# Handovers between the stages of a two-layer transformer kernel reordered, and the second attention's key order changed

## The diff under test

Experts: the first weight is split after the first latent block is copied, the other three copies follow; the accumulators are split at the start of the first attention, which uses other banks meanwhile, and no longer at the end of the experts. First output stage: the first gates use another bank, the split of the next attended block is spread over two tiles, and score columns are read earlier. Qkv stage: the tables are loaded by GpSimd's queue, and weight halves are made in one run. Second attention: keys are sorted by width, widest first; six chunks of the next unit and not three go before a unit's rows, and the lead is 37 in place of 34; up to three maxima go ahead of the scores in each pair of steps. Second output stage: output weights, first block of attention outputs and inverse sums of the first two blocks are loaded and split during the last pair of heads, in the memory that q and k of even pairs held; sums of blocks 2 and 3 are inverted together; each following block is spread one tile earlier, and the products of a block's first tile wait group by group. The cut diff:

```diff
@@ stage_experts, scalar
-            for b in range(NB):
+            def latent(b):
                 act.wait_ge(xl_mm, b + 1)
...
+            latent(0)
             split(0, 0)
+            for b in range(1, NB):
+                latent(b)
...
             looped(act, EXPERTS // 2, body)
-            for b in range(NB):
-                act.wait_ge(down_done, EXPERTS * U)
-                act.activation(G.acch[:, b * TB:(b + 1) * TB], acc[b][:, :], ACT.Copy).then_inc(acc_hi, 1)
@@ stage_attend0, scalar
+            for b in range(NB):
+                act.activation(G.acch[:, b * TB:(b + 1) * TB], G.acc[b][:, :], ACT.Copy).then_inc(acc_hi, 1)
@@ stage_output0
-            return {0: 0, 1: 2, 2: 6, 3: 0}.get(n, 0 if n % 2 else 2)
+            return {0: 4, 1: 2, 2: 6, 3: 0}.get(n, 0 if n % 2 else 2)
...
-                if b + 1 < NB and k == 2:
-                    attended(b + 1, range(NC))
+                if b + 1 < NB and k in (1, 2):
+                    attended(b + 1, (2 * k - 2, 2 * k - 1))
@@ stage_qkv: the tables' loads move from sync to gpsimd
-            weights.high(act, 0, NC)
+            weights.high(act)
             squares(0, 0)
-            weights.high(act, NC, NC + 1)
             squares(0, 1)
-            weights.high(act, NC + 1, None)
...
-            weights.low(dve, 0, NC)
+            weights.low(dve)
@@ Plan
-        self.keys, gap = [], len(wide) / (len(narrow) + 1)
...
+        self.keys = sorted(keys, key=lambda k: -(k[2] - k[1]))
@@ stage_attend1
-    LEAD = 34
+    LEAD = 37
...
-            sequence += chunks[:3] + late + chunks[3:]
+            sequence += chunks[:6] + late + chunks[6:]
...
-                return min(even, 14 + 8 * (p + 1)) if isinstance(i, int) and i == 0 else even
+                return min(even, 17 + 8 * (p + 1)) if isinstance(i, int) and i == 0 else even
...
-                        ahead = len(events) // 2 if j + 2 < steps else len(events)
+                        ahead = min(MB, len(events)) if j + 2 < steps else len(events)
@@ stage_attend1, vector, last pair
+                    if last and u == 2 * NB - 2:
+                        for n in range(2):
+                            half = slice(n * 2 * D, (n + 1) * 2 * D)
+                            dve.wait_ge(w_hi, n + 1)
+                            dve.tensor_tensor(G.out_wl[:, half], wraw[:, 2 * n:2 * n + 2, :].rearrange("p c n -> p (c n)"),
+                                              raw(G.out_wh[:, half]), ALU.subtract).then_inc(w_lo, 1)
...
+                        dve.wait_ge(den_in, 16)
+                        dve.reciprocal(dn[:, :], dn[:, :]).then_inc(rden, 1)
                     if last and u == 2 * NB - 1:
                         onehots()
                         chosen()
...
+                        dve.wait_ge(z_in, 32)
+                        dve.wait_ge(clear, 2)
+                        tokens.done(dve.tensor_copy(G.out_zh[0:H0, :, :], z[:, :, :]))
+                        tokens.done(dve.tensor_tensor(G.out_zl[0:H0, :, :], z[:, :, :], raw(G.out_zh[0:H0, :, :]), ALU.subtract))
@@ stage_output1, tensor
             spread(0)
-            spread(1)
-            weights.ready(pe, 0)
...
-                if k == 1 and b + 2 < NB:
-                    spread(b + 2)
+                if k == 0 and b + 1 < NB:
+                    spread(b + 1)
```

More of the change, by code:

```diff
@@ L541, in stage_experts @@
     t_done, h_done, hh_done, hl_done, down_done = (G.sem("ex_" + n) for n in ("t", "h", "hh", "hl", "down"))
-    acc_hi, acc_lo, sums = G.sem("ex_acc_hi"), G.sem("ex_acc_lo"), G.sem("ex_sums")
+    sums = G.sem("ex_sums")
     U = 2 * NB
@@ L560, in stage_experts @@
         acc = [G.ps[b] for b in range(NB)]
+        G.acc = acc
+        QUERIES_AT = tuple(range(4, 4 + 2 * len(queries.pieces), 2))
         gate = [G.ps[NB + k] for k in range(2)]
@@ L677, in body @@
                         split(i, k // U + 1)
-                    if last and k < len(queries.pieces):
-                        queries.high(act, k, k + 1)
+                    if last and k in QUERIES_AT:
+                        queries.high(act, QUERIES_AT.index(k), QUERIES_AT.index(k) + 1)
             looped(act, EXPERTS // 2, body)
-            for b in range(NB):
-                act.wait_ge(down_done, EXPERTS * U)
-                act.activation(G.acch[:, b * TB:(b + 1) * TB], acc[b][:, :], ACT.Copy).then_inc(acc_hi, 1)
         @block.gpsimd
@@ L748, in body @@
                     hidden(i, k)
-                    if last and k < len(queries.pieces):
-                        queries.low(dve, k, k + 1)
+                    if last and k in QUERIES_AT:
+                        queries.low(dve, QUERIES_AT.index(k), QUERIES_AT.index(k) + 1)
             looped(dve, EXPERTS // 2, body)
[L753 to L756, removed]
 def stage_attend0(nc, G, I):
@@ L897, in _ @@
             chain = Chain(dve, link)
+            for b in range(NB):
+                cols = slice(b * TB, (b + 1) * TB)
+                dve.wait_ge(acc_hi, b + 1)
+                dve.tensor_tensor(G.accl[:, cols], G.acc[b][:, :], raw(G.acch[:, cols]), ALU.subtract).then_inc(acc_lo, 1)
             chain.done(dve.memset(zz[:, :], 0.0))
@@ L1315, in _ @@
                 b, k = t // BT, t % BT
+                if b >= 1 and k == 3:
+                    score_columns(b - 1)
                 total(t)
@@ L1498, in _ @@
         def _(pool):
+            for k, n in enumerate(("cos32", "sin32")):
+                pool.dma_start(cs[k], I[n].rearrange("(t p) d -> p t d", p=P)).then_inc(tab_in, 16)
+            for k, n in enumerate(("q_gamma", "k_gamma")):
+                for m in range(2):
+                    pool.dma_start(gam[:, k, m, :], I[n][m, :].partition_broadcast(P)).then_inc(tab_in, 16)
             pool.memset(vs[:, :, :, HD:2 * HD], 1.0).then_inc(ones_done, 1)
@@ L1639, in stage_attend1 @@
         q, k = [G.q0, M.sb("q", [P, 2, T], F32R)], [G.k0, M.sb("k", [P, 2, T], F32R)]
-        v = M.sb("v", [P, 2, NT, 2, 2 * HD])
+        v0_at = nc.sbuf_base
+        v = [M.sb(f"v{par}", [P, NT, 2, 2 * HD]) for par in range(2)]
+        wraw = nc.alloc_sbuf_tensor_at("l1_wraw", [P, NC, D], F32, offset=v0_at)
         pt = nc.alloc_sbuf_tensor_at("l1_pt", [P, PR, 2, TB], F32, offset=G.qw_at)
@@ L1987, in body @@
                             rows(*at)
+                        if last and u == NB + 1 and j < 4:
+                            half = slice(j // 2 * 2 * D, (j // 2 + 1) * 2 * D)
+                            act.wait_ge(w_in, 16)
+                            act.wait_ge(av_mm, (PAIRS - 1) * KEYS)
+                            act.activation(G.out_wh[:, half], wraw[:, j:j + 2, :].rearrange("p c n -> p (c n)"),
+                                           ACT.Copy).then_inc(w_hi, 1)
                 if last:
@@ L1996, in _ @@
             chain.done(dve.memset(edges[:, :], 0.0))
-            for m in range(BT):
-                last = dve.tensor_copy(mrow[:, m, :], edges[:, 0:2 * HD])
-            chain.done(last)
+            chain.done(dve.tensor_copy(mrow[:, :, :].rearrange("p m n -> p (m n)"), edges[:, 0:BT * 2 * HD]))
             dve.tensor_copy(edges[:, BANK:BANK + P], G.lower[:, :])
@@ L2087, in body @@
                             ranks(NT // 2 + position(u, j) // 7)
+                    if last and u == 2 * NB - 2:
+                        for n in range(2):
+                            half = slice(n * 2 * D, (n + 1) * 2 * D)
+                            dve.wait_ge(w_hi, n + 1)
+                            dve.tensor_tensor(G.out_wl[:, half], wraw[:, 2 * n:2 * n + 2, :].rearrange("p c n -> p (c n)"),
+                                              raw(G.out_wh[:, half]), ALU.subtract).then_inc(w_lo, 1)
+                        dve.wait_ge(av_mm, (PAIRS - 1) * KEYS)
+                        none = before[:, P - 1:P].to_broadcast([P, 2 * TB])
+                        for out in (G.out_zh, G.out_zl):
+                            dve.tensor_copy(out[:, :, :].rearrange("p b n -> p (b n)"), none).then_inc(clear, 1)
+                        dve.wait_ge(den_in, 16)
+                        dve.reciprocal(dn[:, :], dn[:, :]).then_inc(rden, 1)
                     if last and u == 2 * NB - 1:
@@ L2155, in stage_output1 @@
     den_in, rden, rden_out, z_done, gath = (G.sem("o1_" + n) for n in ("den_in", "rden", "rden_out", "z", "gath"))
-    o_in, z_in, r_in, stored = ([G.sem(f"o1_{n}{k}") for k in range(2)] for n in ("o_in", "z_in", "r_in", "stored"))
+    r_in, stored = ([G.sem(f"o1_{n}{k}") for k in range(2)] for n in ("r_in", "stored"))
+    o_in, z_in = [G.sem(f"o1_o_in{b}") for b in range(1, NB)], G.sem("o1_z_in")
     R.out_stored = stored
+    wh, wl, zh, zl = G.out_wh, G.out_wl, G.out_zh, G.out_zl
     with ExitStack() as stack:
         M = Memory(nc, stack, "o1_")
[L2160 to L2166, removed]
+        dn = M.sb("dn", [P, 2 * H0 * TB // P])
+        o = [G.out_o, M.sb("o", [P, NC, TB])]
+        z = M.sb("z", [H0, 2, TB])
```

(79 more changed lines are left out.)

98 lines of the change are left out of this document (53 added, 45 removed).

## The computation

```python
xn = layernorm(x)                      # x: 2048 tokens x 512
x = x + linear_attention0(xn) + experts0(xn)   # 16 experts, 8 of them per token
xn = layernorm(x)
x = x + attention1(xn) + routed1(xn)   # routed1: a block on the 256 best-scored tokens

def attention1(x):                     # 16 heads of 32, causal, window 1024
    q, k, v = heads(x @ w_qkv)
    q, k = rotary(rmsnorm(q) * q_gamma), rotary(rmsnorm(k) * k_gamma)
    mask = (q_idx >= k_idx) & (q_idx - k_idx <= 1024)
    attn = softmax(where(mask, q @ k.T / sqrt(32), -1e30))
    return (attn @ v) @ w_out
```

## The kernel as it stood

| what | value |
|---|---|
| measured, median of 3 | 1728.38 us |
| profiled execution, its own time | 1730.25 us |
| its span | 1728.5 us |
| TensorE busy (matmul) | 1568.6 us, 91% |
| VectorE busy | 1026.2 us, 59% |
| ScalarE busy | 714.2 us, 41% |
| GpSimd busy | 444.2 us, 26% |
| mean granted TensorE clock | 0.955 |
| GpSimd mask of a key tile (L1927) | 192 times, mean 408 ns |
| ScalarE exponential (L1952) | 288 times, mean 809 ns |

### Its profile

How to read it: one execution, slowest core, us unless ns; L and a number is a source line. 1 busy time by engine, 2 the same in 40 slices (tenths; PEclk the granted TensorE clock), 3 DMA queues, 4 the chain that set the end, 5 groups by cost and what they waited for, 6 DMA issues and landing times. The chain is left out here.

```text
span 1728.5 us, 23289 instructions
## 1 busy us (share of the span) xinstructions
PE 1568.6 (91%) x7008; PEld 1077.0 (62%) x7008; DVE 1026.2 (59%) x2751; ACT 714.2 (41%) x1202; POOL 444.2 (26%) x656
## 2 busy tenths in 40 slices
PE   5998999998899989699878989999998976899898
PEld 4887888886656766577644445555554434647484
DVE  5453666665455535789867666666667745485121
ACT  5533665655553323233324445555554542016010
POOL 0000777775100323323311112222221122130000
PEclk9999999999999999799959899999999997999899
DMA  4002212221001323367792404404403006524200
GB/s 165 1 1 80 101 67 100 78 89 49 13 25 55 122 79 122 89 175 194 199 284 106 104 7 108 87 29 110 107 23 91 9 14 217 173 95 195 97 1 12
DMA packets 101257, 158.74 MB, mean 92 GB/s; under 512 B 12836, under 2 KB 63780, under 8 KB 93608
## 3 DMA queue, kind: packets, MB, share of 16 engines
q1 hardware_dynamic: 96936, 147.87, 28.0%
q0 software_dynamic: 1920, 5.51, 1.1%
q10 hardware_dynamic: 2304, 4.20, 0.7%
HBM read 114.67 MB, written 42.87 MB: 91 GB/s over the span
## 5 line engine op out<-in xcount | busy, mean ns | idle before, releaser
L1952 ACT ACTIVATE l_pt<-banks 128x1024 f32<-128x1024 f32 (+3 forms) x288 | 218.0, 809 | 187.3 <-PE banks L1833 186.6
L2017 DVE CUSTOM_DVE_ANT_0 stage<-banks,l_edges 128x384 f32<-128x384 f32 (+3 forms) x384 | 202.3, 542 | 123.1 <-issue 119.9
L1870 PE MATMUL banks<-l_pt,l_v 128*64 128x512 f32 (+3 forms) x1152 | 230.6, 523 | 1.3 <-POOL l_pt L1927 1.3
L697 POOL TENSOR_TENSOR ex_hl<-ex_h,ex_hh 128x512 fp32r<-128x512 f32 x128 | 165.3, 1296 | 85.1 <-ACT ex_hh L665 84.9
L1926 POOL TENSOR_TENSOR l_turn<-l_before 128x2 f32<-128x2 f32 x192 | 39.7, 207 | 438.1 <-ACT l_pt L1952 432.2
L731 DVE SCALAR_TENSOR_TENSOR ex_rw<-banks,ex_wb 128x512 f32<-128x512 f32 x128 | 88.5, 691 | 86.8 <-PE banks L75 86.7
L1870 PEld LDWEIGHTS banks<-l_pt,l_v 128*64 128x64 f32 x1152 | 71.8, 141 | 108.4 <-issue 93.5
L2020 DVE TENSOR_REDUCE l_mx<-banks 128x1 f32<-128x384 f32 (+1 forms) x208 | 113.1, 544 | 36.6 <-PE banks L1811 36.4
L665 ACT ACTIVATE ex_hh<-ex_h 128x512 fp32r<-128x512 f32 x128 | 80.9, 632 | 111.5 <-DVE ex_h L739 111.5
L1811 PE MATMUL banks<-k,q 96*128 96x384 f32 (+3 forms) x296 | 99.0, 419 | 22.9 <-DVE l_mx L2017 9.5
L73 PE MATMUL banks<-ex_xlh,ex_wh 128*128 128x512 f32 x256 | 103.9, 406 | 9.0 <-DVE ex_rw L731 5.7
(11 more groups left out here) (392 smaller groups left out, 3426.9 us busy)
## 6 DMA issues: line engine op xcount, KB each, us to landing
ex_wb<-gates_by_expert SPq DMA_DIRECT2D x16, 1024.0 KB, 4.8
layer_v<-qkv_vs SPq DMA_DIRECT2D x16, 512.0 KB, 3.2
layer_qk<-qkv_yh SPq DMA_DIRECT2D x32, 256.0 KB, 3.7
layer_qk<-qkv_yl SPq DMA_DIRECT2D x32, 256.0 KB, 4.0
l_v<-layer_v SPq DMA_DIRECT2D x8, 1024.0 KB, 16.2
ex_ws<-ew_in SPq DMA_DIRECT2D x16, 384.0 KB, 5.0
l_q<-layer_qk SPq DMA_DIRECT2D x12, 512.0 KB, 7.9
l_k<-layer_qk SPq DMA_DIRECT2D x12, 512.0 KB, 13.5
```

The lines of the kernel that those rows point to most:

```text
L697: pool.tensor_tensor(hl[:, k % RING, :], h[:, k % RING, :], raw(hh[:, k % RING, :]), ALU.subtract).then_inc(hl_done, 1)
L1870: last = pe.matmul(bank[h * 2 * HD:(h + 1) * 2 * HD, (qa - b * BT) * P:(qz + 1 - b * BT) * P], v[:, par, kt, h, :], pt[:, step_part(b, j), ...
L1952: act.activation(pt[:, step_part(b, j), :, 0:width], G.banks[:, 2 * slot:2 * slot + 2, 0:width], ACT.Exp, scale=scale).then_inc(p_done, 1)
L2017: dve.tensor_tensor_reduce(cutoff[:, n % 4, 0:width], G.ps[5 + n % MB][:, 0:width], masked, 1.0, NEG, ALU.add, ALU.max, mx[:, h, m, c:c + ...
```

## A guess before measuring

The prediction took TensorE as the bound, busy 1568.6 of 1728.5 us. Its terms, 13 + 3 + 6 + 3 + 3 = 28 us off 1728.4, gave 1700 us, with a range of 1686 to 1718.

## On the chip

Run time went down by 2.4%.

The kernel takes 1688.65 us, the median of four runs (1685.65 to 1691.2), against 1727.43 us for the kernel before beside them: a ratio of 0.9761, with a 95% interval of 0.974 to 0.9781 (the two medians alone give 0.9776). That is 39 us. The profiled spans went from 1728.5 to 1686.7 us.

A forecast was written before the change was run, and what follows sets the result against it.

The forecast's parts named there:

- all four places in the sum: Second output's entry 13 us plus 3 of clock, qkv entry 6, first expert 3, second attention net 3.
- The experts: At the first expert, splitting its weight before three copies wins about 3 us, moved accumulator copies included.
- The second output's entry: Waits of 6.9 and 9.7 us shrink to about 3, so some 13 go; 3 more counted for clock.
- The late round trip of the inverse sums: Second output: later blocks get their inverses in one late round trip, which about 14 us of matmuls cover.
- The second attention: Row and chunk maxima win 4 and 4 us, masked steps cost 5; net gain 3 us.
- 8 on maxima: Second attention: more chunks ahead of rows and a longer lead win 4 us on row maxima, 4 on chunk maxima.
- 5 for masks: Second attention: wide-first keys put up to seven masked steps in a row at a unit's end, costing 5 us.
- The entry of the qkv stage: Waits of 7.2 and 4.3 us for weights' low halves; with tables off that queue, 6 of 11.5 us go.
- The clock: Around the second output's entry, clock 0.83 with 40.0 us busy; full speed returns at most 7 us, 3 counted.
- The way to end slower: Second attention's narrow tail: TensorE waits 1.2 us for GpSimd in 32 units, 38 us; kernel 1741 us; slower 0.06.

## Looking back

### Why the total was right and most of its terms were not

The time was forecast at 1700 us, within 1686 to 1718, and came out at 1688.65. The mechanism held: TensorE is the limit and the handovers were its idle time. Of 41.8 us between the profiled spans 34.2 are idle time that went and 7.6 are the same 7008 matmuls running in less time. No single handover carries it: the experts give 16.7 us, the second attention 14.4, the second output 7.1 and the first output 4.1. But all four places in the sum were mis-sized, and the first output was not in it. That the total held is in part luck: the experts and the second attention were put 13.7 and 11.4 us too low, the second output and the qkv stage 8.9 and 6 us too high.

**The experts: 3 us forecast, 16.7 measured.** This is the largest part and the step that failed most. Only the 3.3 us wait for the first expert's split weight was counted. It became a wait of 0.7, and the stretch up to the first hidden block 5.1 us shorter, 3.0 of them busy time, because the clock had fallen behind the long wait: the granted clock was 0.65 from 160 us to the first hidden block before, and 1.00 after. Another 4.2 us came at the entry of the first attention, where TensorE's wait of 3.5 us became 0.3. The accumulators' split left this place, a move that the forecast had put into the same 3 us; no run put it back alone. The remaining 7.4 came for the most part from something that the forecast passed over and the section on the change leaves out: the query weights are split in steps 4, 6, 8 and 10 of the last expert iteration and no longer in steps 0 to 3. In four steps in a row VectorE waits, within each step, for ScalarE's copy and ScalarE then for VectorE's next block, so a step takes 3.78 us and not 2.04, and in step 3 the next expert's weight is split as well: TensorE waited 0.94, 1.43 and 3.29 us. With only these steps put back the waits returned to within 0.01 us, the experts took 267.2 and not 261.4 us, and the kernel 1695.9 us. With four steps in a row but later (4 to 7) the waits were 0.58, 1.43 and 1.42 us and the experts took 263.9 us; in every second step two waits of 0.67 and 0.62 us are left.

**The second output's entry: 16 us forecast (13 of waits, 3 of clock), 7.1 measured.** The entry itself did better: 7.05 us in place of 24.59, which is 17.5 won. The forecast's wrong step was to stop there. The rest of the stage became 10.5 us longer, 1.8 of them products that had stood at the entry. In both kernels VectorE splits the next block ahead of the residual sums that free TensorE's banks. In the changed one that split can start only after the block's first tile, because each following block is spread three tiles later and not one earlier, as the section on the change has it: behind the first tile of the block before it, where it was behind the second tile of the block before that (`b + 2` became `b + 1`). TensorE waited 9.3 us for these sums (7.0 before), and the stretch ran at a clock of 0.90 (0.97 before). With the first tile's sum and store put ahead of that split, the stage took 70.3 us and not 77.7; in six traces without that edit it took 77.2 to 80.7. So the order explains 7.4 of the 10.5. By kind, the stage's idle time fell by 10.8 us, and its busy time, where 3 us of clock had been forecast as a gain, rose by 3.8. The late round trip of the inverse sums, which the forecast worried about, cost nothing: its inverses were split straight behind the block's split, with no idle time on VectorE.

**The second attention: a net 3 us forecast, 14.4 measured.** The forecast gained 8 on maxima and charged 5 for masks. TensorE's idle time within the stage fell by 11.3 us (38.0 to 26.7) and its busy time by 3.1. Chunk maxima gave 4.6 (18.6 to 14.0 within the stage), row maxima 2.5 and the waits for ScalarE's copies of rows 5.6 (6.3 to 0.7), which the forecast did not count; the masks cost 1.1 more and not 5, so the narrow tail was no danger. Which of the three new orders did it is settled in part. With the old schedule of the maxima the kernel took 1702.37 us, 14 more than the changed kernel; with only the rule on how many maxima go ahead of the scores put back, 1702.74 us, with runs from 1693.85 to 1704.62; with only the old key order, 1692.85 us. So the rule is the main carrier by time, by its ratio of 0.9817 against 0.9761 some 10 us; what lead and row order add is not told apart from nothing (0 us by the medians, some 5 by the ratios, whose intervals overlap). By kind the parts differ. With the old key order idle time in the stage rose from 26.7 to 35.5 us, so most of the idle time that went hangs on the sorted keys, for which the forecast had only a charge. With the old schedule it rose to 32.7, with only the old rule to 28.3; there the loss is busy time, 10.5 and 11.1 us for the same products, where four executions of the changed attention differ by 4.8. The gains do not add up by part: sorted keys with the old schedule took 541.3 us for the stage, 2 more than the kernel before. And what the rule does directly is small: with the old rule the stage was only 1.3 us behind at the 22nd of 32 units and 12.3 at the last, and 10.3 us of that are busy time, at a clock of 0.94 and then 0.87 where the changed kernel had 0.98 and 0.95. Whether the rule brings that fall about or only makes it likelier stays open.

**The entry of the qkv stage: 6 us forecast, none measured.** The wait for the value weight fell from 7.2 to 2.2 us, as forecast. But TensorE then waited 6.9 us for the first rotated tiles. From its first product there to the first rotated tiles' transposes it took 20.5 us before (695.06 to 715.55) and 20.9 after (674.04 to 694.90): the chain of norm, tables and rotation ended last in both, and the weight's wait had hidden it. Before, VectorE reached the norm's step behind its subtractions for the value weight. After, it waited 4.07 us there for the tables: with their loads on GpSimd's queue, the move that was to win the 6 us, they were ready 14.8 us after the first product and not 12.8. No run put these loads back alone. The step that failed was to take one wait for the limit without asking what waits behind it.

**The first output: nothing forecast, 4.1 measured.** TensorE's wait for the score columns fell from 4.6 to 2.0 us, and the granted clock between the first and the last normalised tile rose from 0.97 to 1.00. In six other traces of this stage as changed the gain was 2.1 to 3.6 us, and no run put it back alone.

**The clock: 3 us forecast, all at the second output, 7.6 measured over the kernel.** By stage, busy time fell by 7.4 us from the start to the first attention, by 2.0 in the first output and by 3.1 in the second attention; it rose by 1.1 in the qkv stage and by 3.8 in the second output. So the clock's gain came where the sum had none, and the stage that was to have it lost. At 1.2 GHz a 128x512 product follows the last one after 0.43 us, at 2.4 GHz after 0.23, as the second output's timelines show. The Trainium skill, "TensorE: Matmul & The Clock Gate", section "What's actually happening", says the same of the direction: the slow level is the default and activity releases it. This trace agrees: behind 3.02 us of idle time in the second output the products started 0.43 us apart, and further on in the same run of products without a wait 0.23 us apart.

**The way to end slower:** the narrow tail with 1.2 us of mask wait in each of 32 units did not come about; TensorE waited for masks 2.4 us in all.

### What to carry to other kernels

When an engine is the limit, price a handover by what its wait costs and by what the clock loses behind it, and then look at what waits next: the qkv stage traded one wait of 7 us for another, and the second output gave back 10.5 of 17.5 us in its rest. Small extra work for two engines that wait on each other should be placed in every second step and away from another extra: the same four weight pieces cost 5.8 us more in steps 0 to 3 than in steps 4, 6, 8 and 10. The Trainium skill, "Perfetto Trace Analysis", section "Optimization Strategy", advises to find an engine's gaps and make what they wait for start sooner; here such changes took 34.2 us of idle time away, but the qkv stage's 6.9 us show that the gap can move.

### What the runs showed of the hardware

The granted clock does not follow the last wait alone. In the last pair of heads the same four products came after 1.33 us of idle time in the kernel with the old rule on the maxima and after 1.32 in the changed kernel, and took 1.26 and 0.87 us. In the experts, with the query weights split in four late steps in a row, three waits of up to 1.43 us left the clock at 1.00. With the weights in the first four steps, a wait of 3.29 us stood behind waits of 0.94 and 1.43 us, and products at the lower level, 0.43 us apart, followed it: the 20 us around had a clock of 0.88 in the kernel before and of 0.91 in the changed one with only these steps put back.
